# Projecting all tiles before the experts, with stack loads, values and maxima rearranged to fit

### What does this kernel compute?

```python
def attn(x, Wqkv, Wo):
    q, k, v = split(x @ Wqkv, 3)            # heads of 16
    q, k = rope(q), rope(k)
    scores = where(causal, q @ k.T / sqrt(16), -inf)
    return softmax(scores) @ v @ Wo
def moe(x, wg, w1, v1, w2):
    weights, idx = top_k(softmax(x @ wg.T), 8)
    weights = weights / sum(weights)
    return sum over chosen e of weights[e] * ((silu(x @ w1[e]) * (x @ v1[e])) @ w2[e])
x = x + layernorm(attn(layernorm(x), Wqkv, Wo))
x = x + layernorm(moe(layernorm(x), wg, w1, v1, w2))
```

### What does the change do?

All 16 tiles are projected ahead of the experts: seven ahead of the waves, nine between them, one in six slots. Values and spilled queries and keys are kept for all four batches. qkTh, qkTl and xn get a second buffer; to make room, buffers of the experts share memory with those of the projection. A tile is normalised by DVE instead of POOL. SP issues the spills of the keys, ACT those of the queries; ACT loads Wqkv. The rows of ones in ks come by DMA from a small tile rather than by two activations. The stacks of each group have a slot of their own. The maxima are transposed in the odd slot, behind the scores, instead of in the even one. The three left-out steps are gone, and the closing of the second batch starts in slot 88 instead of 96.

```diff
-FIRST, SWITCH = -50, 70
+FIRST, SWITCH = -54, 70
-AHEAD = 2 * QT
-PROJECT_AT = [-40 + 4 * t for t in range(AHEAD)] + [36 + 4 * i for i in range(4)] + [76 + 4 * i for i in range(4)]
-NORM_X = [-5] * AHEAD + [-3] * AHEAD
-TURN_X = [-2] * AHEAD + [1] * AHEAD
-CLOSE_AT = [44 + 4 * i for i in range(4)] + [start + 5 * i for start in (96, 126, 168) for i in range(4)]
+PROJECT_AT = [-46 + 4 * t for t in range(7)] + [-10 + 6 * t for t in range(9)]
+BEFORE_W = 8
+TURN_QK = [7 if t < 7 and t != 3 else 5 for t in range(TILES)]
+CLOSE_AT = [46 + 4 * i for i in range(4)] + [start + 5 * i for start in (88, 126, 168) for i in range(4)]
...
-STEP_AT = [2 * (36 + s) if s < PER else 2 * (39 + s) for s in range(STEPS + 2)]
-SPILL_DONE = [PROJECT_AT[QT * b + 3] + 10 for b in range(BATCHES)]
-LOAD_AT = [max(10 * (G - 3) + 1 if G >= SLOTS_STACK else FIRST, SPILL_DONE[G // PERB]) for G in range(GROUPS)]
+STEP_AT = [2 * (36 + s) for s in range(STEPS + 2)]
+SPILL_DONE = [PROJECT_AT[QT * b + 3] + 7 for b in range(BATCHES)]
+LOAD_AT = [max(10 * (G - 3) + 1, SPILL_DONE[G // PERB]) for G in range(GROUPS)]
+X_AT = {-26: 2, -2: 3}
...
-        qkTh = sb("qkTh", [P, 4, P], F32R)
-        qkTl = sb("qkTl", [P, 4, P], F32R)
+        qkTh = sb("qkTh", [P, 2, 4, P], F32R)
+        qkTl = sb("qkTl", [P, 2, 4, P], F32R)
...
-        vs = sb("vs", [P, 2, QT, HEADS, VW])
+        vs = sb("vs", [P, BATCHES, QT, HEADS, VW])
...
 ACT:
-                    wait(act, s_spill, 96 * t)
-                    nc.scalar.copy(qkTh[:], qkT_bank(t).rearrange("p (w n) -> p w n", w=4)).then_inc(qkTh_ready, 1)
-                    spill_high(t)
+                    wait(act, s_spill_q[t % 2], 32 * (t // 2))
+                    wait(act, s_spill_k[t % 2], 32 * (t // 2))
...
+                    nc.scalar.copy(qkTh[:, t % 2], qkT_bank(t).rearrange("p (w n) -> p w n", w=4)).then_inc(qkTh_ready, 1)
+                    spill_queries(t)
...
-                if H % 2 == 0 and n % NWAVE == 2 and 0 <= (n + 3) // NWAVE < GROUPS:
+                if H % 2 and n % NWAVE == 2 and 0 <= (n + 3) // NWAVE < GROUPS:
                     copy_maxima((n + 3) // NWAVE)
...
 PE:
+                else:
+                    if 0 <= n + LEAD < LAST_WAVE:
+                        scores(n + LEAD)
                     if n % NWAVE == 2 and 0 <= (n + 3) // NWAVE < GROUPS:
                         transpose_maxima((n + 3) // NWAVE)
-                elif 0 <= n + LEAD < LAST_WAVE:
-                    scores(n + LEAD)
```

More of the change, by code:

```diff
@@ L93, in f32 @@
             return ap.bitcast(F32)
-        qk_dram = nc.dram_tensor("qk_dram", (2, 2, HEADS * HD, CUTS, SEQ), F32).ap()
+        qk_dram = nc.dram_tensor("qk_dram", (BATCHES, 2, HEADS * HD, CUTS, SEQ), F32).ap()
         max_dram = nc.dram_tensor("max_dram", (2, 2, 2, 2, SEQ), F32).ap()
@@ L107, in build @@
         wqkv_sb = sb("wqkv_sb", [P, KC, 3 * EMB])
-        xn = sb("xn", [P, EMB])
-        xnT = sb("xnT", [P, 2, KC, P])
+        xn = sb("xn", [P, 2, EMB])
         rope_sb = sb("rope_sb", [P, QT, 2, 2, HD])
         rope_cos = sb("rope_cos", [P, 2, 2, HEADS, HD])
-        rope_sin = sb("rope_sin", [P, 2, HEADS, HD])
-        qkTh = sb("qkTh", [P, 4, P], F32R)
-        qkTl = sb("qkTl", [P, 4, P], F32R)
+        sin_xnT = sb("sin_xnT", [P, 2, 2 * EMB])
+        rope_sin = sin_xnT[:, 0].rearrange("p (w h d) -> p w h d", w=2, h=HEADS)
+        xnT = sin_xnT[:, 1].rearrange("p (r c n) -> p r c n", r=2, c=KC)
+        qkTh = sb("qkTh", [P, 2, 4, P], F32R)
+        qkTl = sb("qkTl", [P, 2, 4, P], F32R)
         ln1_stat = sb("ln1_stat", [P, 2, 6])
@@ L160, in build @@
         w2l = sb("w2l", [P, 2, PARTS, EMB], F32R)
[L161 to L165, removed]
+        gateB = wqkv_sb[:].rearrange("p c n -> p (c n)").rearrange("p (k t) -> p k t", k=GRING)
+        hid = rope_cos[:].rearrange("p r w h d -> p r (w h d)")
+        hidh = qkTh[:].rearrange("p r w n -> p r (w n)")
+        hidl = qkTl[:].rearrange("p r w n -> p r (w n)")
+        ybuf = sin_xnT[:].rearrange("p a n -> p (a n)").rearrange("p (t e) -> p t e", t=QT)
         fin_stat = sb("fin_stat", [P, QT, 6])
@@ L180, in score_banks @@
             return GU if n < EARLY else SW
[L182 to L186, removed]
         def qkT_bank(t):
-            return SW[:, t % 2] if t < AHEAD else SIDE[:, :]
+            return SW[:, t % 2] if t < BEFORE_W else SIDE[:, :]
         def attn_bank(T):
@@ L195, in wo_bank @@
             return AC[:, 1, 0:EMB] if T < QT else SIDE[:, 0:EMB]
-        s_ident = sem("s_ident"); s_wqkv = sem("s_wqkv"); s_rope = sem("s_rope"); s_const = sem("s_const")
+        s_ident = sem("s_ident"); s_wqkv = sem("s_wqkv"); s_rope = sem("s_rope"); s_mask = sem("s_mask"); s_const = sem("s_const")
         s_x = [sem(f"s_x{i}") for i in range(QT)]
-        s_xrest = sem("s_xrest")
+        s_xb = [sem(f"s_xb{b}") for b in range(BATCHES)]
         s_prep = sem("s_prep")
-        s_ones = sem("s_ones")
+        s_ones = sem("s_ones"); s_rows = sem("s_rows"); s_krows = sem("s_krows")
         ln1_bn = sem("ln1_bn"); ln1_mean = sem("ln1_mean"); ln1_eps = sem("ln1_eps")
@@ L208, in build @@
         qkT_psum = sem("qkT_psum"); qkTh_ready = sem("qkTh_ready"); qkTl_ready = sem("qkTl_ready")
-        s_spill = sem("s_spill")
+        s_spill_low = [sem(f"s_spill_low{r}") for r in range(2)]
+        s_spill_q = [sem(f"s_spill_q{r}") for r in range(2)]
+        s_spill_k = [sem(f"s_spill_k{r}") for r in range(2)]
         s_load = [sem(f"s_load{k}") for k in range(SLOTS_STACK)]
@@ L279, in _, with load_x, load_close, spill_rest @@
             sp.dma_start(ident_f[:], ident).then_inc(s_ident, 16)
-            sp.dma_start(wqkv_sb[:], wqkv.rearrange("(c p) n -> p c n", p=P)).then_inc(s_wqkv, 16)
-            for i in range(1, QT):
+            sp.dma_start(tile_of(xt, 1), tile_rows(1)).then_inc(s_x[1], 16)
+            sp.dma_start(rope_sb[:], rope.rearrange("(t p) a b d -> p t a b d", p=P)).then_inc(s_rope, 16)
+            for i in range(2, QT):
                 sp.dma_start(tile_of(xt, i), tile_rows(i)).then_inc(s_x[i], 16)
[L283 to L288, removed]
-                sp.dma_start(xt[:, b * QT:(b + 1) * QT, :],
[L290 to L294, removed]
-                b, cols = t // QT, slice((t % QT) * P, (t % QT + 1) * P)
+            sp.dma_start(mask_f, mask).then_inc(s_mask, 16)
+            def load_x(b):
+                sp.dma_start(xt[:, b * QT:(b + 1) * QT, :],
+                             x[b].rearrange("(t p) e -> p t e", p=P)).then_inc(s_xb[b], 16)
+            load_x(1)
+            def load_close():
+                sp.dma_start(wo_sb[:], wo.rearrange("(c p) n -> p c n", p=P)).then_inc(s_const, 16)
+                sp.dma_start(wg_sb[:], wgT.rearrange("(c p) n -> p c n", p=P)).then_inc(s_const, 16)
+            def spill_rest(t):
+                b, cols = t // QT, slice((t % QT) * P, (t % QT + 1) * P)
+                sp.wait_ge(qkTh_ready, t + 1)
+                alone(sp)
+                for m in (0, 1):
+                    sp.dma_start(qk_dram[b, 1, :, m, cols].rearrange("(w p) t -> p w t", p=P),
+                                 f32(qkTh[:, t % 2, 2:4])).then_inc(s_spill_k[t % 2], 16)
                 sp.wait_ge(qkTl_ready, t + 1)
@@ L298, in spill_low @@
                 for k, m in ((0, 1), (1, 2)):
-                    sp.dma_start(qk_dram[b % 2, k, :, m, cols].rearrange("(w p) t -> p w t", p=P),
-                                 f32(qkTl[:, 2 * k:2 * k + 2])).then_inc(s_spill, 16)
+                    sp.dma_start(qk_dram[b, k, :, m, cols].rearrange("(w p) t -> p w t", p=P),
+                                 f32(qkTl[:, t % 2, 2 * k:2 * k + 2])).then_inc(s_spill_low[t % 2], 16)
             def load_stacks(G):
                 b, g, k = G // PERB, G % PERB, G % SLOTS_STACK
-                sp.wait_ge(s_spill, 96 * QT * (b + 1))
+                for r in range(2):
+                    for landed in (s_spill_q, s_spill_k, s_spill_low):
+                        sp.wait_ge(landed[r], 32 * QT // 2 * (b + 1))
                 wait(sp, weigh_psum, NWAVE * (G - SLOTS_STACK + 1))
@@ L308, in load_stacks @@
                     for par in range(2):
-                        rows = qk_dram[b % 2, which].rearrange("(a r d) m t -> r a (d m) t", r=2, d=HD)
+                        rows = qk_dram[b, which].rearrange("(a r d) m t -> r a (d m) t", r=2, d=HD)
                         sp.dma_start(f32(stack[64 * par:64 * par + TERMS, k]),
@@ L344, in load_gates @@
                 wait(sp, gated, s - GRING + 1)
+                if s < GRING:
+                    sp.wait_ge(v_psum, TILES)
                 sp.wait_ge(s_gT, 64 * (b + 1))
@@ L362, in _ @@
                 for t, step in at_slot(H, PROJECT_AT):
-                    if step == 8:
-                        spill_low(t)
+                    if step == TURN_QK[t] + 1:
+                        spill_rest(t)
                 for G, step in at_slot(H, LOAD_AT):
@@ L369, in _ @@
                     store_gates(GT_AT.index(H - 1))
```

(143 more changed lines are left out.)

14 lines of the change are left out of this document (removed).

### What does the profiler show before the change?

One profiled execution on the slowest core, in us unless ns is written; L12 is line 12 of the kernel. 1 busy time (PEld: TensorE's weight loads), 2 busy tenths in 40 slices (PEclk: granted clock), 3 DMA queues, 4 the chain that ended last, 5 costly groups with the idle time before them and its releaser, 6 DMA issues.

```text
span 782.5 us, 11824 instructions
## 1 busy us (share of the span) xinstructions
PE 705.8 (90%) x4148; PEld 506.8 (65%) x4148; DVE 475.0 (61%) x821; ACT 320.9 (41%) x531; POOL 450.9 (58%) x348
## 2 busy tenths in 40 slices
PE   4666988988899999999979999999979999999995
PEld 2333433544466767677747777778768788888884
DVE  3525444565575645566636756667765777867775
ACT  5201333433453344444524455544434444444431
POOL 4610001454056544666705867567999788898874
PEclk9965676997799999999969999999999999999998
DMA  5594312436245445625422433254334545465430
GB/s 176 161 201 124 103 44 43 105 102 140 44 113 139 128 133 145 167 85 140 116 65 68 132 98 107 75 163 138 110 124 142 161 142 162 145 184 160 146 106 27
DMA packets 78347, 95.19 MB, mean 122 GB/s; under 512 B 8848, under 2 KB 51344, under 8 KB 78288
## 3 DMA queue, kind: packets, MB, share of 16 engines
q1 hardware_dynamic: 60880, 86.04, 39.4%
q10 hardware_dynamic: 17408, 8.39, 3.8%
HBM read 79.20 MB, written 15.20 MB: 121 GB/s over the span
## 4 chain that ended last, share of the span: by engine, by line
PE 72%; DVE 8%; issue 6%; POOL 5%; DMA 4%; ACT 3%; ACTq 2%; SPq 0%; POOLq 0%; DVEq 0%
PE GU L971 30%; PE AC L1005 16%; PE OB L908 6%; PE SW L894 3%; PE SIDE L794 3%; DMA qk_dram<-qkTh 3%; PE GU L869 3%; PE SW L850 3%; PE AC L794 2%; DVE negmax L653 2%; ACTq L492 2%; PE SW L869 2%; PE GU L850 2%; PE SIDE L788 1%; POOL ybuf L444 1%
## 5 line engine op out<-in xcount | busy, mean ns | idle before, releaser
L434 POOL TENSOR_TENSOR hidl<-hid,hidh 128x512 fp32r<-128x512 f32 x96 | 129.1, 1345 | 88.5 <-ACT hidh L555 88.1
L971 PE MATMUL GU<-xh,w13h 128*128 128x512 f32 x384 | 160.2, 417 | 1.7 <-POOL w13l L427 1.5
L971 PE MATMUL GU<-xh,w13l 128*128 128x512 f32 x384 | 152.0, 396 | 0.0
L971 PE MATMUL GU<-xl,w13h 128*128 128x512 f32 x384 | 151.9, 396 | 0.0
L427 POOL TENSOR_TENSOR w13l<-w13f,w13h 128x768 fp32r<-128x768 f32 x64 | 130.3, 2037 | 13.9 <-ACT w13h L544 13.9
L498 ACT ACTIVATE probs<-SW 128x1024 f32<-128x1024 f32 x80 | 82.0, 1025 | 135.2 <-PE SW L894 126.4
L551 ACT ACTIVATE hid<-GU 128x512 f32<-128x512 f32 x96 | 57.3, 597 | 176.8 <-PE GU L971 164.9
L728 DVE TENSOR_TENSOR hid<-hid,gateB 128x512 f32<-128x512 f32 x96 | 121.2, 1262 | 3.3
L724 DVE SCALAR_TENSOR_TENSOR hid<-hid,GU 128x512 f32<-128x512 f32 x96 | 65.6, 683 | 60.8 <-ACT hid L551 60.6
L971 PEld LDWEIGHTS GU<-xh,w13h 128*128 128x128 f32 x384 | 72.7, 189 | 19.6 <-issue 6.0
L971 PEld LDWEIGHTS GU<-xh,w13l 128*128 128x128 f32 x384 | 72.5, 189 | 17.2
(11 more groups left out here) (116 smaller groups left out, 1032.5 us busy)
## 6 DMA issues: line engine op xcount, KB each, us to landing
w13f<-w SPq DMA_DIRECT2D x64, 384.0 KB, 3.4
w2f<-w SPq DMA_DIRECT2D x32, 384.0 KB, 3.5
gateB<-gT_dram SPq DMA_DIRECT2D x64, 192.0 KB, 3.3
qk_dram<-qkTh ACTq DMA_DIRECT2D x64, 128.0 KB, 2.1
gateB<-gT_dram SPq DMA_DIRECT2D x64, 128.0 KB, 3.5
qs<-qk_dram SPq DMA_DIRECT2D x32, 192.0 KB, 4.7
ks<-qk_dram SPq DMA_DIRECT2D x32, 192.0 KB, 5.6
qk_dram<-qkTl SPq DMA_DIRECT2D x32, 128.0 KB, 2.3
```

What stands on the lines that cost most here:

```text
L434: nc.gpsimd.tensor_tensor(hidl[:, s % 2], hid[:, s % 2], f32(hidh[:, s % 2]), ALU.subtract).then_inc(hidl_ready, 1)
L971: last = nc.tensor.matmul(GU[:, part], w[:, r % 2, kc, (2 * j + part) * P:(2 * j + part + 1) * P], xx[:, kc, t0:t0 + SEQ], start=(kc == 0 ...
```

### What were the times without the change?

| | before |
|---|---|
| median of 3 runs (lowest to highest) | 784.4 us (782.63 to 785.03) |
| profiled execution, its span | 784.28 us, 782.5 us |
| mean granted TensorE clock | 0.926 |
| busy: PE, PEld | 705.8 us (90%), 506.8 us (65%) |
| busy: DVE, ACT, POOL | 475.0 us (61%), 320.9 us (41%), 450.9 us (58%) |
| DMA | 95.19 MB, mean 122 GB/s |

### What was expected?

The prediction took two stages ahead of the experts, the start and the 36 waves, to bound the kernel where the change acts. Its terms summed as 784.4 - 9 - 4 - 10 - 8 = 753.4, say 754 us, range 738 to 772.

### Did it help?

New time over old: 0.9421, so faster.

The changed kernel takes 736.74 us (734.38 to 739.5, 4 runs) where the kernel before takes 783.51 us (779.47 to 785.03) beside it: a ratio of 0.9421, 95% interval 0.939 to 0.9453. The profiled execution takes 734.38 us, its span is 732.6 us. The forecast was 754 us, 738 to 772. The sign was right; the gain is 47 us where 30 were forecast, and the median lies 1.3 us under the range; the ratio on the 784.4 us that the forecast started from gives 739.0 us (0.9421 x 784.4), at its low end.

A forecast was written before the change was run, and what follows sets the result against it.

The forecast's parts named there:

- The experts start 9 us earlier: Start and 36 waves: first weighing 18 us earlier, less 9 us for seven tiles instead of four at 3 us each.
- The first weighing comes 18 us earlier: Start: with two buffers and seven tiles ahead, the first weighing begins at about 63 us instead of 80.97 us.
- Transposing the maxima later gives 4 us: Waves: transposing the maxima later removes some of TensorE's waiting on the normalised output, by estimate 4 us.
- Four tiles leave the first expert steps: After the experts start: four tiles of the last batch go, about 2.5 us each with transposes, together 10 us.
- The pause gives back 8 us: Between the first two batches: dropping the three-step pause, where TensorE is partly idle, returns about 8 us.
- The strongest way to the other side: Waves: each tile breaks the loop and costs 8 us, not 3; kernel about 799 us; chance of slower 0.08.

The follow-up runs named there:

- the first dose of idle products: Kernel before with one idle 128x512 product, its result read by nobody, added in each of slots 0 to 35: 790.33 us, ratio 1.0102.

### Why was the prediction right in its sign and short by a third?

The main cause of the 47 us is where the projection of the second eight tiles stands, and how far apart. It left two stretches that became shorter by more than it cost elsewhere, the waves beside the closings (by 18.5 us) and the first expert steps (by 15.8 us), and went between the first waves (first to nineteenth exponential), where it is cheap: there TensorE ran at a mean granted clock of 0.68, and six more tiles, one in six slots, lengthened the stretch by 7.4 us only, from 57.2 to 64.6 us, as the clock rose to 0.97. In the two traces, whose spans differ by 49.9 us, that makes 26.9 us (18.5 + 15.8 - 7.4); the start gives 12.6 us, the dropped pause of three steps between the first two batches 10.7 us. What gave the start its 12.6 us was not tried; in the traces TensorE's wait for the loaded keys there falls from 8.9 to 1.7 us. Nor were the tiles put back into the expert steps; that term is read from the two traces alone. That work added between the first waves is paid back was shown by itself: 18 useless products, about 21 us of busy time, added between the first waves of the kernel before lifted the clock from 0.68 to 0.95 and made that kernel slightly faster, a ratio of 0.9932 (0.9898 to 0.9965). That the place and the spacing matter was shown in the changed kernel: with all tiles ahead of the waves it takes 750.37 us, and with the tiles between the waves one in four slots instead of one in six 751.92 us, against 736.74 us. The Trainium skill, page "TensorE: Matmul & The Clock Gate", Part 1, says "the default state is throttled, and activity releases the throttle"; the traces agree, 0.68 without and 0.95 with the added products.

Point by point:

- **The experts start 9 us earlier, since each tile between the waves costs 3 us, and seven stand there instead of four.** This is the step that failed. One price was taken for tiles that came and tiles that went. First to 36th exponential was forecast 9 us longer (5 with the maxima) and became 11.1 us shorter. The six that came to the first 19 waves, one in six slots, cost 2.0 us each against the kernel with all tiles ahead; the three that went had stood one in four slots and gave back 18.5 us, some 6 us each. The spacing alone can make such a difference: with the new tiles one in four slots they cost 4.8 us each. The price had been read from a stretch of five waves in 24 us against five in 16 us, in which tiles one in four slots and closings stood together. The reduced clock was named in the prediction, but as a given, although the two stretches that the price came from show it rise, from 0.71 without tiles to 1.00 with them and the closings.
- **The first weighing comes 18 us earlier, at 63 us.** It comes where it was forecast (first exponential at 64.2 us), but the gain is 12.6 us. The instruction at 80.97 us that was taken for the start of the first weighing belongs to the third wave; the first exponential before is at 76.8 us. Within it the seventh tile was later than 37 us (its queries and keys are copied at 41.9 us, behind a landing of 6.47 us), and the leading waves with two tiles were quicker than forecast (22.3 us from that copy to the first exponential, where 26 were forecast). That the start gained 5.4 us less than forecast hid part of the surplus of the other terms; that the total still came out at the edge of the range is in part luck.
- **Transposing the maxima later gives 4 us.** Neither shown nor refuted. With this undone alone, the changed kernel takes 741.71 us, 5.0 us more, but its ratio of 0.9399 to 0.9532 overlaps 0.939 to 0.9453; first to 36th exponential changes by 1.7 us. The wait that was meant does go, 7.6 us over the whole execution and 2.8 us in the first 19 waves, where another, on the loaded maxima, grows from 2.0 to 3.6 us.
- **Four tiles leave the first expert steps, 2.5 us each, 10 us.** Right in mechanism, the term was too small: steps 0 to 23 became 15.8 us shorter. TensorE's instructions for these tiles in that stage of the kernel before (busy us and mean ns) add up to 15.5 us, 3.9 us a tile:

```profile
L794 PE MATMUL SIDE<-wqkv_sb,xnT 128*128 128x512 f32 (+1 forms) x32 | 11.6, 485 | 0.0
L840 PE MATMUL SIDE<-ident_f,rope_cos 128*128 128x128 f32 x16 | 2.4, 272 | 0.0
L788 PE MATMUL SIDE<-ident_f,xn 128*128 128x128 f32 x8 | 1.5, 272 | 0.0
```

  The 1.72 us that the forecast took for the products of a tile are those for queries and keys alone. Each tile has four more instructions, for the values, about 1 us:

```profile
259.18 1.02 PE L794 MATMUL SIDE<-wqkv_sb,xnT 128*128 128x256 f32 x4
```

  These spans overlap at their ends, so 15.5 us is an upper bound of their own cost. There was a second cost: ScalarE issued four spills of each of these tiles in its own queue. The chain of waits of the kernel before, around the last of them, shows four issues, and behind them the exponential for which TensorE stood still 1.83 us:

```profile
302.77 0.37 ACTq L492
303.14 0.03 issue
303.17 1.40 ACTq L492
304.56 0.03 issue
304.60 0.49 ACTq L492
305.09 0.03 issue
305.12 0.51 ACTq L492
...
306.49 1.03 ACT probs L498
...
308.66 2.86 PE AC L1005 x12
```

  The clock was 0.69 in the 4 us behind it. How the 15.8 us split between the two was not tried.
- **The pause gives back 8 us.** Somewhat too small: 14.9 us at its place, less 4.2 us that came back later, because three waves more now stand beside the later steps. With the pause alone put back the changed kernel takes 747.06 us, 10.3 us more.
- **The strongest way to the other side, every tile breaking the loop of the waves.** It did not happen at one tile in six slots, but it is a real way: with the nine tiles one in four slots the first 19 waves took 17.1 us longer and the kernel 15.2 us longer than the changed one.

### What carries over to other kernels?

Before pricing work that moves between stages, read the granted clock of both: between the first waves, at a mean clock of 0.68, added TensorE work came back in part or whole, while in the expert steps, at 0.99, four tiles of 15.5 us gave back 15.8 us when they left. So the same work has two prices. Try it cheaply by adding idle products to the old kernel, sized by the trace's own duration of one product: 18 of them made it slightly faster, 36 slower. A low clock alone does not make work cheap: where work is spread between other work, lay out which slots write the same PSUM bank, since two slots of spacing were worth 15 us here.

### What did the runs show of the hardware?

TensorE was busy 51.06 of 58.50 us between the first waves, with no wait longer than 1.7 us, and was granted 0.68 of its clock in the mean. That is a mean over both levels: from 76 to 92 us it was busy 15.07 of 16.00 us by the trace, and its clock stood at 0.50. With 18 idle products it was busy 54.74 of 56.00 us between the first waves and granted 0.95. One float32 product of 128x512 stands in the trace as two instructions of 592 ns at full clock, which is why the first dose of idle products was twice what was meant.
